# Graph network on one core: edge loads of two groups at a time, attribute parts stored part by part

**Trace summary.** The page is one execution under the profiler, slowest core; times in us unless marked ns, Lnnn a source line. Parts: engine busy times, 40 slices in busy tenths (PEclk is TensorE's granted clock), DMA queues, the critical chain, the costliest instruction groups (busy, mean ns, idle before and its releaser), DMA issues.

```text
span 6728.9 us, 139094 instructions
## 1 busy us (share of the span) xinstructions
PE 5355.1 (80%) x43398; PEld 4438.8 (66%) x43398; DVE 3163.4 (47%) x8955; ACT 1816.0 (27%) x3898; POOL 1944.0 (29%) x2176
## 2 busy tenths in 40 slices
PE   0089999994777777777777777849995997997997
PEld 0089999994666666666666666629994664664664
DVE  4289999993444444444444444450003333334344
ACT  1055555553011111111111111120003444444344
POOL 2521111111555655655656566400000000000000
PEclk8599999997888898888889888979997998998998
DMA  3134444443443343434434334307773443443443
GB/s 63 39 154 196 198 198 200 200 200 135 106 105 106 105 105 104 107 103 106 107 104 105 105 106 106 84 10 292 291 293 128 163 162 121 166 164 116 168 164 126
DMA packets 467319, 944.36 MB, mean 140 GB/s; under 512 B 111430, under 2 KB 398648, under 8 KB 429576
## 3 DMA queue, kind: packets, MB, share of 16 engines
q1 hardware_dynamic: 310295, 753.73, 30.6%
q0 software_dynamic: 58320, 119.99, 7.0%
q10 hardware_dynamic: 98640, 69.90, 4.2%
HBM read 692.71 MB, written 253.12 MB: 141 GB/s over the span
## 4 chain that ended last, share of the span: by engine, by line
PE 68%; issue 11%; another core or an unknown queue 6%; DVE 5%; DVEq 3%; ACT 3%; POOL 2%; ACTq 1%; DMA 1%; SPq 1%; POOLq 0%
PE ps L1051 17%; PE ps L1019 9%; PE ps L918 8%; PE ps L940 8%; PE ps L1009 6%; PE ps L903 6%; PE ps L1007 5%; PE ps L901 2%; DVEq L366 2%; PE ps L1008 1%; DVE BIG L1342 1%; POOL ACC L597 1%; DVE ACC L1351 1%; PE ps L1067 1%
## 5 line engine op out<-in xcount | busy, mean ns | idle before, releaser
L674 POOL DMA_INDIRECT BIG<-table,IDX x1664 | 1593.0, 957 | 1145.7 <-ACT IDX L771 632.9
L1351 DVE TENSOR_TENSOR ACC<-ACC,ps 128x257 f32 x1664 | 701.0, 421 | 1113.8 <-remote 1005.7
L1007 PE MATMUL ps<-T,BIG 128*128 x3328 | 733.7, 300 | 408.1 <-issue 353.9
L1019 PE MATMUL ps<-BIG 128*128 128x257 f32 x3328 | 956.6, 436 | 29.2 <-issue 14.5
L1009 PE MATMUL ps<-BIG,ident 128*128 128x128 f32 x3328 | 823.9, 331 | 81.4 <-issue 81.3
L1007 PEld LDWEIGHTS ps<-T,BIG 128*128 128x128 f32 x3328 | 583.2, 210 | 449.1 <-issue 429.9
L1019 PEld LDWEIGHTS ps<-BIG 128*128 128x128 f32 x3328 | 692.2, 223 | 172.0 <-DVE ACC L1351 42.3
L771 ACT ACTIVATE IDX<-SRC 128x4 int32 (+1 forms) x416 | 85.1, 205 | 2385.6 <-remote 2065.4
L1051 PE MATMUL ps<-BIG 128*128 128x384 bf16 x3675 | 615.3, 328 | 134.6 <-DVE BIG L1290 134.6
L918 PE MATMUL ps<-H,ACC 128*128 128x128 f32 x4802 | 690.6, 284 | 0.0
L1009 PEld LDWEIGHTS ps<-BIG,ident 128*128 128x128 f32 x3328 | 571.1, 214 | 170.9 <-issue 141.7
(11 more groups left out here) (201 smaller groups left out, 5663.4 us busy)
## 6 DMA issues: line engine op xcount, KB each, us to landing
weight_mat<-ACC SPq DMA_DIRECT2D x49, 3136.0 KB, 9.3
BIG<-weight_mat SPq DMA_DIRECT2D x49, 3136.0 KB, 10.2
BIG<-count_mat SPq DMA_DIRECT2D x75, 1568.0 KB, 6.6
REL_WT<-count_mat SPq DMA_DIRECT2D x72, 1568.0 KB, 6.5
BIG<-in_edge_attr SPq DMA_DIRECT2D x1664, 64.0 KB
count_mat<-BIG SPq DMA_DIRECT2D x49, 1568.0 KB, 12.8
BIG<-rel_tab ACTq DMA_DIRECT2D x416, 128.0 KB
BIG<-table,IDX POOLq DMA_INDIRECT x1664
```

The lines of the kernel that those rows point to most:

```text
L674: pool.indirect_dma_start(G[:, q * QUAD + u, :], None, tables[1], bass.IndirectOffsetOnAxis(ap=IDX[:, q, u:u + 1], axis=0)).then_inc(gathe ...
L1007: pe.matmul(to, DT[:, q % 2, u * P:(u + 1) * P], T1[:, b[q * QUAD + u], :], start=True, stop=False)
L1019: pe.matmul(PS[4 + u][:, 0:2 * F + 1], D[k * QUAD + u], HE[:, k * QUAD + u, :], start=True, stop=True).then_inc(sum_ready, 1)
L1351: dve.tensor_tensor(to, to, PS[4 + u][:, 0:2 * F + 1], ALU.add).then_inc(slots_free, 1)
```

**Starting point.**

- median of three: 6730.62 us
- profiled execution: 6730.73 us, span 6728.9 us
- edge stage, 1700 to 4300 us: busy of 2600 us: PE 2021.86, PEld 1715.40, DVE 1119.78, ACT 281.19, POOL 1554.47
- the same: granted TensorE clock, DMA share: 0.88, 0.40 to 0.41
- loads of RELB in the stage: 416 of 128 KB
- loads of A18 in the stage: 416 of 18 KB
- gathers, and attribute loads by SyncE: 1664 and 1664
- stores of `at_tab`: 3 of 2496 KB, 8.5 / 15.0 / 19.9 us from issue to landing (min, median, max)

**Task.**

```python
def _L1_gnn_ref(x, edge_attr, mW1, mb1, mW2, mb2, ...):
    src, dst = (edge_index[0], edge_index[1])
    msg_in = jnp.concatenate([x[src], x[dst], edge_attr], axis=-1)      # 128 + 128 + 2 columns
    msgs = jnp.maximum(msg_in @ mW1 + mb1, 0.0) @ mW2 + mb2
    agg = jax.ops.segment_sum(msgs, dst, num_segments=num_nodes)
    ...
```

**Modification.** The table `at_tab` is laid out (18, rows, 128) in place of (rows, 18, 128). It is stored in 18 transfers, one for each of its 18 leading indices (three copies of six parts), in place of three. In the edge stage RELB and A18 are loaded for two quads by one transfer each, issued after the relu of every second quad; the semaphores go from one for each quad to one for each pair. The bytes moved are the same.

```diff
-        at_tab = nc.dram_tensor("at_tab", (TROWS, KA, P), BF16).ap()
+        at_tab = nc.dram_tensor("at_tab", (KA, TROWS, P), BF16).ap()
...
-            for j in range(PARTS):
-                act.dma_start(at_tab[:, j * 2 * PARTS:(j + 1) * 2 * PARTS, :].rearrange("(g p) k e -> p g (k e)", p=P),
-                              PT.rearrange("p g k e -> p g (k e)")).then_inc(at_out, 16)
+            for k in range(KA):
+                act.dma_start(at_tab[k, :, :].rearrange("(g p) e -> p g e", p=P), PT[:, :, k % (2 * PARTS), :]).then_inc(at_out, 16)
...
-            def load_quad(step, q):
-
-                act.dma_start(RELB[:, q, :], rel_tab[:, bass.ds(step * P, QUAD * P)].broadcast_to([P, QUAD * P])).then_inc(relb_in[q], 16)
-                act.dma_start(A18[0:KA, q, :].rearrange("k (u e) -> k u e", e=P),
-                              at_tab[bass.ds(step, QUAD), :, :].rearrange("u k e -> k u e")).then_inc(a18_in[q], 16)
+            def load_quads(step, h):
+
+                act.dma_start(RELB[:, 2 * h:2 * h + 2, :].rearrange("p q e -> p (q e)"),
+                              rel_tab[:, bass.ds(step * P, 2 * QUAD * P)].broadcast_to([P, 2 * QUAD * P])).then_inc(relb_in[h], 16)
+                act.dma_start(A18[0:KA, 2 * h:2 * h + 2, :].rearrange("k q e -> k (q e)"),
+                              at_tab[:, bass.ds(step, 2 * QUAD), :].rearrange("k u e -> k (u e)")).then_inc(a18_in[h], 16)
...
-                if more:
-                    load_quad(i * U + (q + QUADS) * QUAD, q)
+                if more and q % 2:
+                    load_quads(i * U + (q - 1 + QUADS) * QUAD, q // 2)
...
-                    pe.wait_ge(a18_in[q], (i + 1) * 16)
+                    pe.wait_ge(a18_in[q // 2], (i + 1) * 16)
...
-                    dve.wait_ge(relb_in[q], (i + 1) * 16)
+                    dve.wait_ge(relb_in[q // 2], (i + 1) * 16)
```

More of the change, by code:

```diff
@@ L279, in build_gnn @@
         a18_clear, idx_free = sem("attr2_rows_cleared"), sem("index_slots_free")
-        relb_in = [sem(f"rel_quad_in{k}") for k in range(QUADS)]
-        a18_in = [sem(f"attr2_quad_in{k}") for k in range(QUADS)]
+        relb_in = [sem(f"rel_quads_in{k}") for k in range(QUADS // 2)]
+        a18_in = [sem(f"attr2_quads_in{k}") for k in range(QUADS // 2)]
         hid_ready, relu_done = sem("edge_hidden_ready"), sem("edge_relu_done")
@@ L792, in _ @@
             act.wait_ge(rel_out, 16)
-            act.wait_ge(at_out, 16 * PARTS)
-            for q in range(QUADS):
-                load_quad(q * QUAD, q)
+            act.wait_ge(at_out, 16 * KA)
+            for h in range(QUADS // 2):
+                load_quads(h * 2 * QUAD, h)
             with act.Fori(0, BODIES - 1) as i:
@@ L1333, in _ @@
             dve.memset(A18_, 0.0)
-            dve.wait_ge(at_out, 16 * PARTS)
+            dve.wait_ge(at_out, 16 * KA)
             link(dve.memset(ACC[:, :, :], 0.0))
```

**Forecast.** The prediction took ScalarE's store issues as on the chain that sets the end, and the edge stage as paced by something other than its loads. 6731 + 42 (store) - 20 (traffic saved) = 6753 us, range 6640 to 6800 us.

**After the run.** The kernel needs nearly the same time, 0.16% more.

The changed kernel takes 6741.73 us (median of 39 runs, 6737.83 to 6747.12), the kernel before 6730.06 us beside it (39 runs, 6725.36 to 6736.35). The ratio is 1.0016, 95% interval [1.0011, 1.0021]: slower by 11.7 us in the medians, a small loss and a certain one. The profiled execution took 6740.53 us with a span of 6738.7 us.

What follows compares the result with a forecast made beforehand.

Steps and rivals of the forecast that it cites:

- the store costs 42 us: ScalarE's store of attribute parts before normalising nodes: eighteen transfers hold it about 51 us in place of 9, 42 us more.
- the price of a small run: In the attribute store: about 30 ns per 256-byte run, estimated from queue means, so 29,952 runs take 56 us on 16 engines.
- ScalarE is let go some 5 us before the queue is empty: At the new store: ScalarE goes on after about 51 us of the 56 us of transfers.
- nothing in the edge stage waits for these loads: Edge stage: loads come four groups ahead and something else sets the pace, so ScalarE's saved issues are off the path.
- The 8 issues and 800 runs: Edge-stage loads, put on sixteen groups: from 8 issues and 800 runs to 4 issues and 292 runs.
- traffic saved would give 20 us: Edge stage: less traffic for the other queues, put at 20 us won.
- the second pair's load would still come in time: Edge stage: later loads cut the second pair's lead from about 15 to 5 us, still longer than the 3.3 us wait.
- The strongest way to the other side: Edge stage: unnamed waits queue behind small runs; 1.2 us won per body gives 125 us, time 6650 us; no separate chance.
- something else: Edge stage: an unidentified pace-setter other than the loads; SyncE waits for free slots in only 53.7 of 2600 us.
- the band to which only 0.15 was given: Whole kernel: time within 0.2% of before, chance 0.15; faster by over 0.2% had 0.32, slower by over 0.2% had 0.53.

**Why the prediction was right, and where its sizes were off.**

**The main cause.** The kernel became slower because ScalarE issues the store of the attribute parts as eighteen transfers of 256-byte runs in place of three of 1,536-byte runs, and each issue is held until the queue has taken its runs: 33.7 us in place of 8.9, on the chain that leads to the edge stage, with TensorE idle behind it. On a chip where the kernel before took 6699.1 us, it took 6724.6 with this part of the change alone (new table, single loads), 25.5 us more; with the eighteen stores issued by SyncE and the rest as changed it took 6689.4, 9.8 us less than before. About half of the loss, 12 us by the medians of the whole change, comes back in the edge stage. Together: 6741.7 us against 6730.1.

**The prediction that the store costs 42 us.** The place and the mechanism were right, the size was too large: 24.8 us in the trace. The term that was mis-sized is the price of a small run. It was put at 30 ns, by a line through two queues' means at 709 and 2,429 bytes, drawn on to 256 bytes. The measured one: 29,952 runs went out between 1594.3 us and about 1632 us (the last issue at 1625.8 and at most 6.1 us to its landing), which is 16 engines x 37.6 us / 29,952 = 20 ns each. The old store, by the same sum, took 22.2 us for 4,992 runs, 71 ns for each, near the 75 that the line gives at 1,536 bytes: it was the drawing on to 256 bytes that went wrong. Why these runs came out a third cheaper than the line isn't shown; the queues' means mix runs of several sizes, loads and stores. Six times shorter runs are not six times cheaper, 3.5 times only. In its direction this agrees with a rule of the Trainium skill (DMA: Bandwidth & Descriptors, "Why small descriptors are slow (HBM only)"), by which each packet carries a fixed overhead of about 3 cycles and small ones so lose bandwidth: here 12.8 bytes per ns and engine at 256 bytes against 21.6 at 1,536.

The other figure of this term, that ScalarE is let go some 5 us before the queue is empty, came out at 3.9 us for the new store (1628.0 to about 1632). The old store, from whose 9 us it was taken off, had let ScalarE go 13.3 us before its last landing (1604.6 and 1617.9). So of the 24.8 us, 15.4 are transfers that take longer (37.6 for 22.2), and 9.4 are the head start that the old store gave: its three issues were through while over half of the transfers' time was still to come.

**That nothing in the edge stage waits for these loads.** Right but for a small rest. The kernel before without any of them in the loop was 9.8 us faster, 0.13% [0.04, 0.22], with a stage of some 2640 us. The 8 issues and 800 runs that the prediction puts on sixteen groups are those of one body, four groups; the sum doesn't use them.

**That traffic saved would give 20 us.** Too much: about 12 us by the medians (16.6 in one pair of profiles), 6.4 us (0 to 12) with the joined loads alone where the kernel before took 6699.1 us, and 9.8 us (3 to 15) as the ceiling there, with all of these loads left out. The term had no row behind it, and that it was less traffic that won, and not fewer issues, isn't shown.

**That the second pair's load would still come in time, with a lead of about 5 us.** Right: VectorE waited for a load of the broadcast destinations once, 3.4 us at the very start of the stage, as before (3.3 us).

**The strongest way to the other side,** that the unnamed waits of ScalarE and VectorE were transfers or instruction fetches queued behind the small runs, with 125 us to win. It falls: with those loads left out the kernel won 9.8 us, and ScalarE's unnamed waits were 2212 us of 2600, not fewer than the 2034 before.

**What paces the stage,** which the prediction left open as "something else": GpSimd's gathers. Its time before is filled with gathers (1554 us of 2600), the gaps between two of them (425) and the wait for new indices (620); a burst of eight with the wait behind it took 12.8 us, twice in a body. With half of the gathers left out the kernel took 6093.3 us against 6727.5, a body 19.6 us in place of 25.7. The stage was not short of bandwidth: the DMA engines were busy for 0.41 of the time at 112 GB/s in that run, and for 0.40 at 105 GB/s before. Whether it is GpSimd's issuing or the gathers' own transfers that hold the others is open: that run halved both.

**The sum and the chances.** 6753 us was forecast and 6741.7 measured: both terms were too large, +42 for +25 and -20 for about -12, and their errors, 17 and 8 us, partly cancel, which is luck. More than half of the chance was put on a loss over 0.2%, and it came out at 0.16%, inside the band to which only 0.15 was given, because the store was over-priced by 17 us. The range, 6640 to 6800 us, was wide enough to hold nearly any outcome.

**What to carry to other kernels.**

A layout that makes a loop's loads long makes the one store that writes it short-run, and the issuing engine pays for that run by run while its queue is full: issue such a store from an engine with nothing to do then (here SyncE, some 20 us better by the two ratios to the kernel before). Before trimming loads in a loop, run the kernel once without them; here that would have shown a ceiling of some 10 us at once. And where an engine works in an unbroken series but for one wait, it is a candidate for the pace, however idle the others look; a run with half of its work shows whether it is (here 634 us less).

**What the runs showed of the hardware.**

An issue isn't always the 0.3 us that the loads in the loop show: the eighteen stores took about 1.95 us each, from the fourth on, whether ScalarE or SyncE issued them, and the third of the old ones 6.59 us. 1.95 us is near the pace at which the transfers went out, 1,664 runs x 20 ns / 16 engines = 2.1 us for one store: once its queue is full, the issuing engine goes at the speed of the transfers.

While GpSimd issues a burst of eight gathers, ScalarE and VectorE sit in waits whose releaser the profile doesn't name (10 and 5 us on the mean, up to 11.7 and 7.5), although TensorE's products that they need are shown as done: the product for which the ScalarE step at 3024.95 us waits had ended by about 3018.6.

```profile
3018.20 0.44 PE L1009 MATMUL ps<-BIG,ident 128*128 128x128 f32 x2
3024.95 0.21 ACT L771 ACTIVATE IDX<-SRC 128x4 int32 x1 [10.83 <-remote]
```

The waits end about 2 us after the burst, and they are absent in the run with half of the gathers. What holds ScalarE and VectorE back in that time was not found.
